# Gate projection of a Mamba-style block with plain fp32 operands in place of split ones

**Trace summary.** The page is one execution under the profiler, slowest core; times in us unless marked ns, Lnnn a source line. Parts: engine busy times, 40 slices in busy tenths (PEclk is TensorE's granted clock), DMA queues, the critical chain, the costliest instruction groups (busy, mean ns, idle before and its releaser), DMA issues.

```text
span 536.3 us, 7055 instructions; the slowest of 8 cores (530.7 to 536.3 us)
## 1 busy us (share of the span) xinstructions
PE 466.9 (87%) x2206; PEld 372.1 (69%) x2206; DVE 453.9 (85%) x758; ACT 327.4 (61%) x565; POOL 350.9 (65%) x246
## 2 busy tenths in 40 slices
PE   2969969896999969996999889996999699997674
PEld 2638658784888758884887668775888488775551
DVE  1698699969996999979996999699997999898852
ACT  4536547754965757674875676575765496746420
POOL 5554456865777657864976667865886588855541
PEclk9988979999799989999999989997999989999878
DMA  8936443275146435365327524464328414412200
GB/s 222 318 95 150 146 119 101 91 240 154 44 119 191 144 119 137 81 198 154 93 86 214 148 71 137 128 207 116 105 78 233 152 48 128 128 57 78 71 28 20
DMA packets 24596, 69.00 MB, mean 129 GB/s; under 512 B 3216, under 2 KB 3744, under 8 KB 23152
## 3 DMA queue, kind: packets, MB, share of 16 engines
q1 hardware_dynamic: 24144, 67.95, 43.3%
q10 hardware_dynamic: 288, 0.52, 0.4%
q0 software_dynamic: 128, 0.09, 0.2%
HBM read 68.22 MB, written 0.33 MB: 128 GB/s over the span
## 4 chain that ended last, share of the span: by engine, by line
DVE 42%; PE 34%; issue 10%; POOL 6%; ACT 6%; DMA 2%; SPq 0%; POOLq 0%; DVEq 0%; ACTq 0%
DVE dec L871 12%; DVE conv L826 11%; PE bank L323 9%; PE bank L325 9%; PE bank L324 9%; DVE hdl L853 6%; DVE hin L842 3%; POOL wgl L1110 3%; PE bank L414 3%; DVE sg L978 2%; POOL wcl L1103 2%; DMA rawc<-w_tiles 2%; ACT conv L616 2%; DVE ysv L906 1%; DVE ygl L912 1%
## 5 line engine op out<-in xcount | busy, mean ns | idle before, releaser
L826 DVE SCALAR_TENSOR_TENSOR conv<-bank,ctab,conv 128x511 f32<-128x511 f32 (+3 forms) x240 | 169.4, 706 | 40.9 <-ACT conv L616 34.3
L323 PE MATMUL bank<-hTh,wch 128*128 128x512 f32 (+1 forms) x324 | 136.3, 421 | 40.2 <-DVE conv L826 38.4
L1103 POOL TENSOR_TENSOR wcl<-rawc,wch 128x512 fp32r<-128x512 f32 x81 | 108.2, 1336 | 84.8 <-ACT wch L586 84.1
L325 PE MATMUL bank<-hTh,wcl 128*128 128x512 f32 (+1 forms) x324 | 130.6, 403 | 0.0
L324 PE MATMUL bank<-hTl,wch 128*128 128x512 f32 (+1 forms) x324 | 130.3, 402 | 0.0
L323 PEld LDWEIGHTS bank<-hTh,wch 128*128 128x128 f32 x324 | 65.3, 202 | 60.4 <-issue 46.5
L616 ACT ACTIVATE conv<-bank,ctab 128x512 f32<-128x512 f32 x80 | 59.8, 747 | 57.7 <-PE bank L325 57.7
L1110 POOL TENSOR_TENSOR wgl<-rawg,wgh 128x1024 fp32r<-128x1024 f32 x32 | 79.5, 2486 | 19.5 <-ACT wgh L593 19.5
L1115 POOL TENSOR_TENSOR wol<-rawo,woh 128x1024 fp32r<-128x1024 f32 x30 | 72.9, 2430 | 19.0 <-ACT woh L602 17.9
L324 PEld LDWEIGHTS bank<-hTl,wch 128*128 128x128 f32 x324 | 65.7, 203 | 13.6 <-issue 1.7
L325 PEld LDWEIGHTS bank<-hTh,wcl 128*128 128x128 f32 x324 | 65.5, 202 | 13.7
(11 more groups left out here) (144 smaller groups left out, 801.7 us busy)
## 6 DMA issues: line engine op xcount, KB each, us to landing
rawc<-w_tiles SPq DMA_DIRECT2D x81, 256.0 KB, 3.2
rawg<-w_gate SPq DMA_DIRECT2D x32, 512.0 KB, 5.5
rawo<-w_out SPq DMA_DIRECT2D x32, 512.0 KB, 4.3
dec<-cs_scr SPq DMA_DIRECT2D x8, 1024.0 KB, 9.1
dec<-lora_a SPq DMA_DIRECT2D x1, 1024.0 KB, 10.3
ysv<-lora_b SPq DMA_DIRECT2D x1, 1024.0 KB, 14.8
weff<-ffn_w SPq DMA_DIRECT2D x1, 1024.0 KB, 14.8
sg<-x ACTq DMA_DIRECT2D x2, 256.0 KB, 6.3
```

The source lines that it names most:

```text
L323: nc.tensor.matmul(out_, wh, xh, start=first, stop=False)
L325: return nc.tensor.matmul(out_, wl, xh, start=False, stop=last)
L826: V.scalar_tensor_tensor(out=o, in0=i, scalar=tab(g, w + TAPS - 1 - s), in1=o, op0=ALU.mult, op1=ALU.add).then_inc(done, 1)
L1103: G.tensor_tensor(wcl[:, m % NW].rearrange("p k n -> p (k n)"), rawc[:, m % NRAW, :], wch[:, m % NW].rearrange("p k n -> p (k n)").bitcast ...
```

**Old kernel.**

| what | value |
|---|---|
| measured time, three runs | 544.77 us median (542.18 to 546.7) |
| profiled execution: span of its slowest core | 536.3 us (the profiler's own execution) |
| busy: TensorE / VectorE / GpSimd / ScalarE | 466.9 / 453.9 / 350.9 / 327.4 us |
| chain that ended last, by engine | VectorE 42%, TensorE 34%, issue 10%, GpSimd 6%, ScalarE 6% |
| gate weights, low parts on GpSimd (L1110) | 32 of 2486 ns, 79.5 us |
| gate weights, high parts on ScalarE (L593) | 32 of 1043 ns, 33.4 us |
| VectorE hdl (L853), 64 instructions | shortest 547, median 559, mean 949, longest 2355 ns |
| VectorE start-up polynomial sg (L978), 9 instructions | shortest 680, median 694, mean 1371, longest 2736 ns |
| TensorE idle ahead of gate matmuls, put down to wgl | 2.2 us in all |

**Computes.**

```python
h = x * rsqrt(mean(x * x, -1) + EPS) * norm_w            # x: 2 x 512 x 512
proj = einsum('bsd,od->bso', h, in_proj_w)               # fp32
gate = proj[..., :D_INNER]                               # D_INNER = 8192, 8 groups of 1024
hBC  = silu(causal_conv(proj[..., D_INNER:D_INNER + CONV_DIM], conv_w, conv_b))
...                                                      # state space scan of hid, B, C
yg = y * silu(gate)
ygr = yg.reshape(b, s, 8, 1024); ygr *= rsqrt(mean(ygr * ygr, -1) + EPS)
out = einsum('bsd,od->bso', ygr.reshape(b, s, D_INNER) * gnorm_w, out_proj_w)
x = layernorm(x + residual + out)
...                                                      # a 512 x 512 layer with LoRA, layernorm
```

**Modification.** The gate's weights are no longer split. A group's four pieces are loaded into one of two whole buffers, a group ahead, and a gate half is four plain fp32 matmuls, one for each 128 of the contraction, with an fp32 copy of the normed own tokens (`hTo`) that GpSimd makes once, at the start, by adding their high and low parts. ScalarE's 32 copies and GpSimd's 32 subtractions go. The last piece of the output weights, which lay in the gate's split buffers, has buffers of its own.

```diff
--- before.py
+++ after.py
@@ -44,7 +44,7 @@
-GATE_SPLIT = (6 - NT, 0, 2, 3)
+GATE_LOAD = (1, 4, 5, 8)
@@ -116,9 +116,10 @@
-        rawg = sb("rawg", [P, 2, GC])
-        wgh = sb("wgh", [P, KD, GC], F32R)
-        wgl = sb("wgl", [P, KD, GC], F32R)
+        wg = sb("wg", [P, 2, KD, GC])
+        hTo = sb("hTo", [P, KD, P])
+        wxh = sb("wxh", [P, 2 * D], F32R)
+        wxl = sb("wxl", [P, 2 * D], F32R)
@@ -244,11 +245,12 @@
-            def load_gate(q):
-                if q >= NG * KD:
+            def load_gate(g, k):
+                if g > LAST:
                     return
-                need(sp, wg_lo, q - 1)
-                sp.dma_start(rawg[:, q % 2, :], w_gate[q // KD, q % KD]).then_inc(ld_g[q % 2], 16)
+                need(sp, gate_a, g - 1)
+                need(sp, gate_b, g - 1)
+                sp.dma_start(wg[:, g % 2, k, :], w_gate[g, k]).then_inc(ld_g[g % 2], 16)
@@ -293,19 +295,15 @@
                     load_tile(g * NT + t + NRAW + 2)
...
+                    if t in GATE_LOAD:
+                        load_gate(g + 1, GATE_LOAD.index(t))
@@ -370,7 +368,8 @@
             def gate_half(g, h):
-                pe.wait_ge(wg_lo, (g + 1) * KD)
+                pe.wait_ge(ld_g[g % 2], 16 * KD * (g // 2 + 1))
+                pe.wait_ge(s_hTo, 1)
@@ -378,10 +377,9 @@
-                tok = slice(OWN, SEQ)
                 for k in range(KD):
-                    ins = split3(o[:, :], hTh[:, k, tok], hTl[:, k, tok],
-                                 wgh[:, k, hs(h)], wgl[:, k, hs(h)], k == 0, k == KD - 1)
+                    ins = nc.tensor.matmul(o[:, :], hTo[:, k, :], wg[:, g % 2, k, hs(h)],
+                                           start=(k == 0), stop=(k == KD - 1))
                 ins.then_inc((gate_a, gate_b)[h], 1)
@@ -586,12 +584,6 @@
-            def split_gate(q):
-                g, k = divmod(q, KD)
-                act.wait_ge(ld_g[q % 2], 16 * (q // 2 + 1))
-                need(act, gate_a, g)
-                nc.scalar.copy(wgh[:, k, :], rawg[:, q % 2, :]).then_inc(wg_hi, 1)
@@ -926,12 +909,10 @@
                 dve.wait_ge(ld_o[q % 2], 16 * (q // 2 + 1))
-                if q == NG * NPAIR - 1:
-                    dve.wait_ge(gate_b, NG)
-                else:
+                if q < NG * NPAIR - 1:
                     dve.wait_ge(outp, q - 1)
@@ -1104,16 +1085,10 @@
-            def gate_lo(q):
-                k = q % KD
-                pool.wait_ge(wg_hi, q + 1)
-                G.tensor_tensor(wgl[:, k, :], rawg[:, q % 2, :], wgh[:, k, :].bitcast(F32), ALU.subtract
-                                ).then_inc(wg_lo, 1)
@@ -1187,10 +1162,10 @@
             tile_lo(3)
-            gate_lo(0)
-            gate_lo(1)
+            pool.wait_ge(s_hTl, KD)
+            G.tensor_tensor(hTo[:, :, :], hTh[:, :, OWN:].bitcast(F32), hTl[:, :, OWN:].bitcast(F32), ALU.add
+                            ).then_inc(s_hTo, 1)
             tile_lo(4)
-            gate_lo(2)
```

More of the change, by code:

```diff
@@ L178, in build @@
         ld_dec = sem("ld_dec")
-        wc_hi, wc_lo, wg_hi, wg_lo, wo_hi, wo_lo = (
-            sem(n) for n in "wc_hi wc_lo wg_hi wg_lo wo_hi wo_lo".split())
+        wc_hi, wc_lo, wo_hi, wo_lo, s_hTo = (
+            sem(n) for n in "wc_hi wc_lo wo_hi wo_lo s_hTo".split())
         proj, tap3, tap2, tap1, taps, silu, turn, hev, hhi, hlo, btk = (
@@ L219, in y_bank, with out_weights @@
             return bank[7 - part] if (g, h) == (LAST, 1) else bank[6 + h]
-        def out_weights(w, wc, wg, q):
+        def out_weights(w, wc, wx, q):
             if q == NG * NPAIR - 2:
@@ L226, in out_weights @@
             if q == NG * NPAIR - 1:
-                return wg[:, 0, :]
+                return wx[:, :]
             return w[:, q % 2, :]
@@ L277, in _ @@
             load_tile(3)
-            load_gate(0)
-            load_gate(1)
+            load_gate(0, 0)
+            load_gate(0, 1)
             sp.dma_start(lb, lora_b).then_inc(s_lb, 16)
@@ L286, in _ @@
             sp.dma_start(weff[:, :, :], ffn_w).then_inc(s_kern, 16)
-            load_gate(2)
-            load_gate(3)
+            load_gate(0, 2)
+            load_gate(0, 3)
             sp.wait_ge(s_cs, NC)
@@ L295, in _ @@
                         load_out((g - 1) * NPAIR + 1)
-                    if t == 1 and g > 0:
-                        load_gate(g * KD + 3)
+                    if t in GATE_LOAD:
+                        load_gate(g + 1, GATE_LOAD.index(t))
                     if t == 4:
-                        load_gate((g + 1) * KD)
                         load_decay(g)
-                    if t == 5:
-                        load_gate((g + 1) * KD + 1)
                     if t == 6 and g > 0:
@@ L307, in _ @@
                     if t == 8:
-                        load_gate((g + 1) * KD + 2)
                         load_out(g * NPAIR)
@@ L440, in project_out @@
                     pe.wait_ge(taps, NTILES - 1)
-                wh, wl = out_weights(woh, wch, wgh, q), out_weights(wol, wcl, wgl, q)
+                wh, wl = out_weights(woh, wch, wxh, q), out_weights(wol, wcl, wxl, q)
                 for i in range(2):
@@ L601, in split_out @@
                     need(act, outp, q - 1)
-                nc.scalar.copy(out_weights(woh, wch, wgh, q), rawo[:, q % 2, :]).then_inc(wo_hi, 1)
+                nc.scalar.copy(out_weights(woh, wch, wxh, q), rawo[:, q % 2, :]).then_inc(wo_hi, 1)
             def conv_last(n):
@@ L722, in _ @@
             conv_last(0)
-            split_gate(0)
             conv_last(1)
-            split_gate(1)
             split_tile(4)
@@ L728, in _ @@
             nc.scalar.copy(ra[0:RANK, :], bank[6][0:RANK, :]).then_inc(s_abc, 1)
-            split_gate(2)
             conv_last(2)
@@ L771, in _ @@
                         conv_silu(n - 1)
-                    if g > 0 and t in GATE_SPLIT:
-                        split_gate(g * KD + GATE_SPLIT.index(t))
                     if g < LAST and t in (4, 5):
@@ L782, in _ @@
                         nc.scalar.copy(rb[0:RANK, :], bank[7][0:RANK, :]).then_inc(s_abc, 1)
[L783 to L786, removed]
                     if g == 0 and t in (5, 6):
@@ L928, in split_out @@
                 dve.wait_ge(ld_o[q % 2], 16 * (q // 2 + 1))
-                if q == NG * NPAIR - 1:
-                    dve.wait_ge(gate_b, NG)
-                else:
+                if q < NG * NPAIR - 1:
                     dve.wait_ge(outp, q - 1)
                 dve.wait_ge(wo_hi, q)
-                V.tensor_copy(out_weights(woh, wch, wgh, q), rawo[:, q % 2, :]).then_inc(wo_hi, 1)
+                V.tensor_copy(out_weights(woh, wch, wxh, q), rawo[:, q % 2, :]).then_inc(wo_hi, 1)
             def own_part(g, slot):
@@ L1105, in tile_lo @@
                                 ).then_inc(wc_lo, 1)
-            def gate_lo(q):
-                k = q % KD
-                pool.wait_ge(wg_hi, q + 1)
-                G.tensor_tensor(wgl[:, k, :], rawg[:, q % 2, :], wgh[:, k, :].bitcast(F32), ALU.subtract
-                                ).then_inc(wg_lo, 1)
             def out_lo(q):
                 pool.wait_ge(wo_hi, q + 1)
-                G.tensor_tensor(out_weights(wol, wcl, wgl, q), rawo[:, q % 2, :],
-                                out_weights(woh, wch, wgh, q).bitcast(F32), ALU.subtract
+                G.tensor_tensor(out_weights(wol, wcl, wxl, q), rawo[:, q % 2, :],
+                                out_weights(woh, wch, wxh, q).bitcast(F32), ALU.subtract
                                 ).then_inc(wo_lo, 1)
@@ L1202, in _ @@
                         own_inputs(g, 0)
[L1203 to L1208, removed]
                     if g > 0:
```

**After the run.** New time over old: 0.9712, so faster.

| what | before | after |
|---|---|---|
| measured time, median of four runs each | 545.32 us | 528.61 us (528.33 to 528.95) |
| ratio, 95% interval | | 0.9712 (0.9671 to 0.9753) |
| profiled execution, slowest core | 536.3 us | 526.5 us |
| busy: TensorE / VectorE / GpSimd / ScalarE | 466.9 / 453.9 / 350.9 / 327.4 us | 472.0 / 439.9 / 276.2 / 297.5 us |

The kernel became 16.7 us faster, where 546 us, practically no change, was forecast. Where one execution of a kernel fell into a slower state, in which the cores of one die show a lower granted clock, its median counts that execution and its ratio does not (530.71 us with it and 530.23 without, where ScalarE's copies are put back).

A forecast was written before the change was run, and what follows sets the result against it. TensorE (slots 4 and 5) and VectorE (slots 6 to 0) were taken to share the limit. Terms +11 - 8 - 3 - 1.5 = -1.5 us, with two thirds of VectorE's gain about +1: 546 us, range 535 to 556.

The forecast's parts named there:

- GpSimd's share: Groups and start-up: without GpSimd's gate subtractions, VectorE gains 8 us and 3 us, TensorE's waits 1.5 us.
- VectorE's freedom: Slots 6 and 0: two collisions, about 1.1 us a group, 8 us; start-up: some 4 us before the new addition.
- the new addition: Start-up: GpSimd's added work takes about 1 us off the 4 us gain there, leaving 3 us.
- waits: TensorE's 2.2 us of waiting for wgl goes, with 1.5 us of it counted for the end.
- discount: Only some two thirds of the VectorE gain counted, as GpSimd's moved subtractions may collide; turns -1.5 into about +1 us.
- TensorE's share: Gate halves, slots 4 and 5: plain fp32 costs about 0.7 us more a half, 16 halves, 11 us, without slack.
- The way named for the other side: GpSimd and ScalarE hold up more: VectorE gains 2 us or more a group, near 537 us; over 1% faster: 0.25.

The follow-up runs named there:

- the later measurement: The changed kernel as it is, measured again beside the kernel before on another chip: 528.1 us against 538.99 us, ratio 0.9807.

**Why the prediction was wrong.**

**The cause of the gain.** The kernel became faster because GpSimd no longer makes 32 subtractions of 2.5 us for the gate's weights, and so no longer holds VectorE up. With those subtractions put back into the changed kernel as work that hardly anything waits for, it took 543.15 us, where the kernel before took 539.05 and the changed one 528.1; with ScalarE's copies put back it took 530.71 us, a ratio that cannot be told from the changed kernel's. Taken out of the kernel before alone, with the matmuls left in split form, the subtractions gave 12.3 us (526.7 us). A small part of that is not VectorE's: in the kernel before TensorE's matmuls waited 2.2 us in all for the low parts, 1.5 of them in group 1.

**GpSimd's share: right in size.** The prediction priced VectorE's freedom at 8 us in the groups and 4 at the start, less 1 for the new addition, and 1.5 us for waits, 12.5 us in all. Measured, without the new addition, it is 5.2 us at the start (the kernel before without its first four subtractions took 533.84 us) and 7.1 us in the groups. The spread over the groups was another: each was priced at 1.1 us, and without the subtractions group 1 went from 58.4 to 56.6 us on core 7 and each of groups 3 to 6 from 58.8 to 58.2. The prediction then counted only two thirds of the part in the groups, for fear that other subtractions would collide in their turn. Such collisions are there: VectorE has eight short instructions, the decay steps, in slot 5 and again in slot 6, and those of slot 6 took 4.05 us before and 4.90 after. But those of slot 5 went the other way (4.88 to 3.79), and the sum needed no discount.

**TensorE's share: the step that failed.** The prediction said that a gate half of four plain fp32 matmuls costs 0.7 us more than the twelve of the split form, sixteen times, "in the stretch where TensorE has no slack", 11 us. The size holds in the trace: after the gate half the three taps of slot 5 start 0.7 us later than in the split form without the subtractions. That the time goes to the end was wrong. The changed kernel is only 1.4 us above that run (528.1 and 526.7 us), less than the two measurements can tell apart; with ScalarE's copies in both, the ratios 0.9814 and 0.977 put it at 2.4 us. Groups 3 to 6 take 58.1 us each in the changed kernel and 58.2 in that run.

Where the 1.4 us of a group's two halves went can be followed in group 3. One half's part went into TensorE's own idle time: it waited 0.69 us in slot 6 and 4.14 us in slot 7 for VectorE in the split form, and 3.52 us in the plain one. The other half's 0.7 us did reach VectorE, in slot 5, and was given back there by luck. The eight decay steps of slots 5 and 6 come up against GpSimd's subtraction for the output weights. In the split form the steps of slot 5 began at 225.56 us and the 2.39 us subtraction at 225.58, and they took 4.90 us. In the changed kernel the steps began 0.7 us later, counted from slot 4, but the subtraction 1.4 us later, as ScalarE's copy that it waits for stands behind the second gate half. So four steps ran at their usual 0.28 us, and all eight together took 3.79 us. Against this gain of 1.1 us the steps of slot 6 lost 0.3 (4.63 to 4.90 us). The prediction has neither the idle time nor this shift; that a stretch of 6 us is full of TensorE does not say what the group costs, as the two engines meet again in slots 6 and 7, and there VectorE is last.

With 1.4 us in place of 11 and without the discount the prediction's own terms give 1.4 - 12.5, some -11 us; the later measurement has 528.1 - 538.99 = -10.9. The way named for the other side, a gain of 2 us or more a group on VectorE's part, is not what happened: of the groups behind the start-up only group 1 gained 2 us (58.4 to 56.4), and groups 3 to 6 went from 58.8 to 58.1 us each.

**What stays open.** In the first measurement the gain was 16.7 us. The changed kernel had nearly the same time in both; the kernel before was at 545.32 and at 538.99 us, and its runs of the first measurement, apart from the profiled one at 536.3 us of span, have no trace to say why.

**Which instructions were held.** In the changed kernel, on core 7, a decay step (tensor_scalar) lasts 272 ns at the shortest and 2478 at the longest, and hdl (a subtraction with two inputs in SBUF) 544 and 2735 ns. The taps of the convolution, which read PSUM and one SBUF input, have a median of 748 ns and never pass 751:

```profile
L809 DVE SCALAR_TENSOR_TENSOR conv<-bank,ctab,conv x240: 343/748/751, 26.6 to 485.3; 128x511 f32<-128x511 f32 x40, 128x509 f32<-128x509 f32 x40, 128x510 f32<-128x510 f32 x32, 128x128 f32<-128x128 f32 x8
```

The Trainium skill, page "SBUF — State Buffer", section "Who interferes with whom", says that GpSimd and VectorE share one pair of ports, and that when VectorE is in a two-port mode the one that issues first holds the pair for its whole instruction and the other is blocked. It counts tensor_scalar among the instructions that can enter such a mode; it says that one with two inputs in SBUF contends with a GpSimd instruction that reads SBUF, and that one with at most one SBUF input, outside the two-port modes, does not. The trace agrees: a held decay step lasts about as long as GpSimd's 2.4 us subtraction, and the taps are never held. So a decay step is the worst thing to set beside these subtractions: 0.28 us of work that can wait for 2.4.

**What to carry to other kernels.**

Price work on GpSimd by what it does to VectorE's instructions beside it, and look at shortest and longest durations of one group, not the mean: a short instruction that at times lasts as long as GpSimd's is being held. Time added to an engine that is full in one stretch is only lost if that engine is also last where the engines meet again; follow the group to its end before it is added up. Ask of each added term where the engine that pays it is idle later in the same group. Sum each side in full once it is measured from rows; here a discount for collisions that might move turned a forecast of -1.5 us into +1, while the collisions that did move cancelled out.

**What the runs showed of the hardware.**

**A plain fp32 matmul of 512 columns** is 0.86 us, two records 0.43 us apart, where an fp32r one is 0.23 us, both at a granted clock of 1.00: 3.8 times. The Trainium skill, page "FP8 and Floating Point Precision", section "TensorE Precision Notes", counts four passes through the array for true fp32; the 3.8 is near it.

**The same kernel settled into two rhythms.** In the profiled execution of the first measurement cores 2 and 3 of the changed kernel ended at 506.5 and 512.9 us, the others between 515.4 and 526.5; in that of the later measurement all eight ended between 521.2 and 523.9. From 80 to 440 us on cores 7 and 2 (busy by stretch, and VectorE's decay steps):

```profile
80.00:440.00 360.00, 338.46 (x1624) 263.76 (x1623) 321.90 (x557) 220.87 (x394) 202.49 (x143) 0.97 0.40 136
...
L854 DVE TENSOR_SCALAR dec<-dec,tmq 128x128 f32<-128x128 f32 x96 | 52.6, 619 | 0.0
```

```profile
80.00:440.00 360.00, 360.00 (x1688) 282.80 (x1687) 306.24 (x576) 227.77 (x410) 209.14 (x148) 0.93 0.43 140
...
L854 DVE TENSOR_SCALAR dec<-dec,tmq 128x128 f32<-128x128 f32 x96 | 19.8, 280 | 0.0
```

In this stretch no decay step on core 2 meets GpSimd (280 ns each against 619), TensorE never stops, and a group takes some 56 us instead of 58.1, although its granted clock is lower (0.93, with stretches at 0.81). On core 7 TensorE waits 3.5 us in slot 7 and comes back at the lower of its two levels: the clock granted from 240 to 247 us is 0.76 on average, and fell to 0.5, which is 1.2 GHz, after that wait. From ScalarE's first tap of slot 7 to that of slot 8 it is 9.5 us there and 4.4 on core 2.

What parts the two cores is the place of the subtraction. On core 2 the clock was 0.81 from 216 to 230 us, and the second gate half of group 3 took 4.38 us where it took 3.60 on core 7. The eight decay steps began 12.59 us after ScalarE's first tap of slot 4 (12.27 on core 7) and were through in 1.66 us; the subtraction, which stands behind that gate half, began at 14.15 us (12.98 on core 7). That the lower clock set this rhythm off is read from these rows and not shown by a run.
